# Ten inverse deviations of the last norms by ScalarE's square root and VectorE's reciprocal, with new orders and banks

### What does this kernel compute?

```python
def _layernorm(x, g, b):                      # EPS = 1e-05
    mu = jnp.mean(x, axis=-1, keepdims=True)
    var = jnp.mean(jnp.square(x - mu), axis=-1, keepdims=True)
    return (x - mu) * jax.lax.rsqrt(var + EPS) * g + b

def reference(x, adj, ...):                   # x: (16, 512, 128) f32, adj: (512, 512) i32
    x = norm(x + gnn(x, adj))                 # norm 0: two graph attentions, the first unmasked
    y = attend(x, w_qkv, adj)                 # 8 heads of 16 columns, masked by adj
    z = layernorm(x + y, ln1_g, ln1_b)        # norm 1
    f = relu(z @ w1 + b1) @ w2 + b2
    x = norm(x + layernorm(z + f, ln2_g, ln2_b))    # norm 2 inside, norm 3 outside
    return x
```

### Which lines change?

The ten parts named in `ROOT_BY_ACT` get their inverse deviation in another way: ScalarE takes `sqrt(var + eps)` (`deviation`), and VectorE takes the reciprocal right ahead of the scaling that needs it (`invert`). The other parts stay on GpSimd. The lists of calls of all engines and the table of banks are written anew; the diff below shows the functions, GpSimd's list, the start and the end of the others', and a stretch with eight added warm-up products. Also, `x_nat` of sample 1 is loaded ahead of that of sample 0, and all stores count on one semaphore.

```diff
--- before.py
+++ after.py
+ROOT_BY_ACT = ((0, 3, 1), (0, 3, 2), (1, 1, 1), (1, 1, 2), (1, 2, 0), (1, 2, 1), (1, 2, 2),
+               (1, 3, 0), (1, 3, 1), (1, 3, 2))
...
@@ -294,10 +299,17 @@
 
         def norm_steps(s, i, p, k):
 
-            def steps(r):
+            def steps(r, q):
+                if (r, i, q) in ROOT_BY_ACT:
+                    return 0
                 return 4 if (r, i) in SCALED_BY_ACT else 2
             parts = 1 if i == 0 else PARTS
-            return sum(parts * steps(r) for r in range(s)) + (0 if i == 0 else p) * steps(s) + k
+            return sum(steps(r, q) for r in range(s) for q in range(parts)) + sum(
+                steps(s, q) for q in range(0 if i == 0 else p)) + k
+
+        def roots_so_far(s, i, p):
+
+            return sum((r, j) == (s, i) and q <= p or j == i and r < s for r, j, q in ROOT_BY_ACT)
 
         def part_tiles(p):
...
@@ -572,42 +585,32 @@
             low_part(0, 0)
             stack(0, 0, 2)
             inverse_deviation(1, 0, 0)
+            add_bias2(1)
             stack(1, 1, 1)
             stack(1, 0, 2)
-            add_bias2(1)
             residual1(0, 0)
             inverse_deviation(0, 1, 0)
+            affine1(0, 0, 0)
             residual1(0, 1)
-            affine1(0, 0, 0)
+            affine1(0, 0, 1)
             residual1(0, 2)
             inverse_deviation(0, 1, 1)
-            inverse_deviation(0, 1, 2)
-            affine1(0, 0, 1)
             affine1(0, 1, 0)
             affine1(0, 1, 1)
+            inverse_deviation(0, 1, 2)
             inverse_deviation(0, 2, 0)
             affine1(0, 2, 0)
+            inverse_deviation(0, 3, 0)
             affine1(0, 2, 1)
             inverse_deviation(0, 2, 1)
             inverse_deviation(1, 1, 0)
-            inverse_deviation(0, 3, 0)
-            inverse_deviation(0, 3, 1)
             inverse_deviation(0, 2, 2)
             affine1(1, 0, 0)
             affine1(1, 0, 1)
-            inverse_deviation(1, 1, 1)
-            inverse_deviation(1, 1, 2)
             affine1(1, 1, 0)
+            affine1(1, 2, 0)
             affine1(1, 1, 1)
-            affine1(1, 2, 0)
-            inverse_deviation(1, 2, 0)
             affine1(1, 2, 1)
-            inverse_deviation(0, 3, 2)
-            inverse_deviation(1, 2, 1)
-            inverse_deviation(1, 2, 2)
-            inverse_deviation(1, 3, 0)
-            inverse_deviation(1, 3, 1)
-            inverse_deviation(1, 3, 2)
 
         @block.scalar
...
+            def deviation(s, i, p):
+
+                act.wait_ge(S[f"ln{i}_step"][s], count(f"ln{i}_step", s, 2 * T, 2 * TAIL_TILES[p][1]))
+                nc.scalar.activation(var[i][s][:, part_tiles(p)], mv[i][s][:, part_tiles(p), 1], ACT.Sqrt,
+                                     bias=eps_b[:, 0:1]).then_inc(S[f"ln{i}_root"][s], 1)
+
...
@@ -760,31 +769,31 @@
             load_first()
             relu_out1(0, 0)
             relu_out1(0, 1)
-            relu_out1(1, 0)
+            keep_rows()
             copy_h1(0, 0)
-            relu_out1(1, 1)
             factors1(0)
             copy_h1(0, 1)
+            relu_out1(1, 0)
+            relu_out1(1, 1)
             copy_h1(0, 2)
-            keep_rows()
             copy_h1(0, 3)
             positive1(0, 0)
             positive1(0, 1)
+            load_tables()
             elu_twice1(0, 0, 0)
+            positive1(0, 2)
             elu_twice1(0, 0, 1)
-            positive1(0, 2)
             positive1(0, 3)
             elu_twice1(0, 1, 0)
             elu_twice1(0, 1, 1)
+            copy_h1(1, 0)
             factors1(1)
-            load_tables()
...
@@ -882,10 +891,20 @@
             take_group(1, 3)
             copy_y1T(1, 0)
             relu_hid(1, 0)
+            deviation(1, 1, 1)
+            deviation(1, 1, 2)
+            deviation(0, 3, 1)
+            deviation(1, 2, 0)
             copy_y1T(1, 1)
+            copy_y1T(1, 2)
+            deviation(0, 3, 2)
             relu_hid(1, 1)
-            copy_y1T(1, 2)
+            deviation(1, 3, 0)
             relu_hid(1, 2)
+            deviation(1, 2, 1)
+            deviation(1, 2, 2)
+            deviation(1, 3, 1)
+            deviation(1, 3, 2)
 
         @block.vector
...
@@ -1146,10 +1166,21 @@
                 for t in range(lo, hi):
                     nc.vector.bn_aggr(mv[i][s][:, t, :], stat[i][s][:, t, :]).then_inc(S[step][s], 1)
 
+            def invert(s, i, p):
+
+                dve.wait_ge(S[f"ln{i}_root"][s], roots_so_far(s, i, p))
+                nc.vector.reciprocal(rstd[i][s][:, part_tiles(p)], var[i][s][:, part_tiles(p)]
+                                     ).then_inc(inverted, 1)
+                inverted_so_far[0] += 1
+                dve.wait_ge(inverted, inverted_so_far[0])
+
             def scale_half(s, i, p):
 
                 _, src, dst, signal = norms[i]
-                dve.wait_ge(S[f"ln{i}_rstd"][s], norm_steps(s, i, p, 3 if (s, i) in SCALED_BY_ACT else 2))
+                if (s, i, p) in ROOT_BY_ACT:
+                    invert(s, i, p)
+                else:
+                    dve.wait_ge(S[f"ln{i}_rstd"][s], norm_steps(s, i, p, 3 if (s, i) in SCALED_BY_ACT else 2))
                 for t in range(*norm_range(i, p)):
                     last = nc.vector.tensor_scalar(dst[s][:, t, :], src[s][:, t, :], mv[i][s][:, t, 0:1],
...
@@ -1169,7 +1200,10 @@
 
             def finish_half(s, p):
 
-                dve.wait_ge(S["ln2_rstd"][s], norm_steps(s, 2, p, 2))
+                if (s, 2, p) in ROOT_BY_ACT:
+                    invert(s, 2, p)
+                else:
+                    dve.wait_ge(S["ln2_rstd"][s], norm_steps(s, 2, p, 2))
                 dve.wait_ge(S["x1b_ready"][s], count("x1b_ready", s))
                 dve.wait_ge(S["weighted"][s], count("weighted", s, T, TAIL_TILES[p][1]))
...
@@ -1251,22 +1285,22 @@
 
             set_constants()
             prepare_fc()
+            column_masks()
             local_max1(0)
+            row_flags()
             arguments1(0)
-            column_masks()
+            prepare_hand()
             clamp1(0)
+            row_masks()
             weights1(0, 0)
             weights1(0, 1)
             weights1(0, 2)
             weights1(0, 3)
-            row_masks()
-            prepare_hand()
+            unmask_empty_rows()
             prepare_heads()
             normalise1(0, 0)
             normalise1(0, 1)
-            row_flags()
...
-            residual2(0, 0)
+            statistics(0, 2, 0)
             scale_half(0, 1, 2)
-            statistics(0, 2, 0)
+            normalise_heads(1, 0)
             weight_half(0, 0)
             mask_scores(1, 11)
             finish_half(0, 0)
+            mask_scores(1, 12)
+            statistics(0, 3, 0)
             residual2(0, 1)
-            mask_scores(1, 12)
-            normalise_heads(1, 0)
             normalise_heads(1, 1)
+            add_heads(1, 0)
             statistics(0, 2, 1)
-            add_heads(1, 0)
             statistics(1, 1, 0)
             weight_half(0, 1)
-            statistics(0, 3, 0)
             residual2(0, 2)
             finish_half(0, 1)
-            statistics(0, 3, 1)
             statistics(0, 2, 2)
             scale_half(1, 1, 0)
             weight_half(0, 2)
+            statistics(0, 3, 1)
+            finish_half(0, 2)
             scale_half(0, 3, 0)
-            finish_half(0, 2)
+            statistics(0, 3, 2)
             normalise_heads(1, 2)
             normalise_heads(1, 3)
             add_heads(1, 1)
+            add_heads(1, 2)
             statistics(1, 1, 1)
-            add_heads(1, 2)
             statistics(1, 1, 2)
             residual2(1, 0)
+            statistics(1, 2, 0)
             scale_half(1, 1, 1)
-            statistics(0, 3, 2)
             scale_half(1, 1, 2)
-            statistics(1, 2, 0)
+            weight_half(1, 0)
+            finish_half(1, 0)
             scale_half(0, 3, 1)
-            weight_half(1, 0)
+            statistics(1, 3, 0)
+            scale_half(0, 3, 2)
             residual2(1, 1)
+            scale_half(1, 3, 0)
+            residual2(1, 2)
             statistics(1, 2, 1)
-            finish_half(1, 0)
-            residual2(1, 2)
+            statistics(1, 2, 2)
             weight_half(1, 1)
-            statistics(1, 2, 2)
-            statistics(1, 3, 0)
             finish_half(1, 1)
             weight_half(1, 2)
+            finish_half(1, 2)
             statistics(1, 3, 1)
-            finish_half(1, 2)
-            scale_half(0, 3, 2)
             statistics(1, 3, 2)
-            scale_half(1, 3, 0)
             scale_half(1, 3, 1)
             scale_half(1, 3, 2)
 
...
             begin()
-            keep_busy(8, side("f1_rows", 0))
+            keep_busy(8, side("h1_0", 0))
+            spread_attention()
             hidden1(0, 0)
-            spread_attention()
             hidden1(0, 1)
+            spread_params()
+            node_scores1(0)
+            count_rows()
```

(192 more changed lines are left out.)

33 lines of the change are left out of this document (9 added, 24 removed), and 32 rows, old and new, of the table BANK.

### Where does the old version spend its time?

The page is one execution under the profiler, slowest core; times in us unless marked ns, Lnnn a source line. Parts: engine busy times, 40 slices in busy tenths (PEclk is TensorE's granted clock), DMA queues, the critical chain, the costliest instruction groups (busy, mean ns, idle before and its releaser), DMA issues.

```text
span 142.1 us, 2607 instructions; the slowest of 8 cores (139.6 to 142.1 us)
## 1 busy us (share of the span) xinstructions
PE 117.6 (83%) x885; PEld 82.9 (58%) x885; DVE 107.0 (75%) x299; ACT 79.0 (56%) x140; POOL 56.3 (40%) x102
## 2 busy tenths in 40 slices
PE   7899999999999987782669699998999999973600
PEld 7457788976688874432458455654756667642400
DVE  0043596858879689897956779899899789888783
ACT  3133142561629973243737979969799889531300
POOL 7993000300006330368840040350404851867872
PEclk9999959999999999999999999999999999997555
DMA  3998400000000000006810000482000000010002
GB/s 107 235 307 280 144 5 0 2 0 0 5 0 0 2 0 0 0 0 189 253 57 25 7 2 0 133 250 65 2 5 0 0 5 0 0 37 0 25 0 92
DMA packets 6081, 7.93 MB, mean 56 GB/s; under 512 B 689, under 2 KB 5169, under 8 KB 5810
## 3 DMA queue, kind: packets, MB, share of 16 engines
q1 hardware_dynamic: 5458, 6.82, 16.2%
q10 hardware_dynamic: 416, 0.40, 1.3%
q0 software_dynamic: 192, 0.52, 1.2%
HBM read 4.07 MB, written 0.52 MB: 32 GB/s over the span
## 4 chain that ended last, share of the span: by engine, by line
PE 44%; DVE 22%; POOL 10%; issue 10%; ACT 7%; DMA 3%; POOLq 1%; DVEq 0%
PE side L1540 7%; POOL rstd L515 5%; DVE probs L1198 4%; PE sc L1540 4%; PE side L1653 4%; PE sc L1640 3%; PE side L1445 3%; PE side L1520 3%; DMA W<-in_first_weights_dram 3%; DVE stat L1143 3%; PE side L1586 3%; PE sc L1520 2%; POOL var L510 2%; PE side L1512 2%; ACT probs L722 2%
## 5 line engine op out<-in xcount | busy, mean ns | idle before, releaser
L1640 PE MATMUL sc<-Qs,Ks 99*128 99x256 bf16 x128 | 23.2, 274 | 0.7 <-DMA Qs<-att 0.7
L1198 DVE TENSOR_TENSOR probs<-sc,neg_heads 128x1024 f32<-128x1024 f32 x18 | 21.6, 1221 | 1.8 <-PE sc L1640 1.6
L722 ACT ACTIVATE probs<-probs 128x1024 f32<-128x1024 f32 x18 | 18.8, 1054 | 3.7 <-DVE probs L1198 3.4
L1640 PEld LDWEIGHTS sc<-Qs,Ks 99*128 99x128 bf16 x128 | 11.4, 98 | 7.2 <-issue 2.4
L1653 PE MATMUL side<-probs,v 128*32 128x256 f32 x224 | 15.0, 385 | 0.4 <-ACT probs L722 0.3
L510 POOL TENSOR_SCALAR var<-mv 128x1 f32<-128x1 f32 (+2 forms) x20 | 4.9, 243 | 24.4 <-DVE mv L1147 24.3
L515 POOL TENSOR_TENSOR rstd<-var,minus_half 128x1 f32<-128x1 f32 (+2 forms) x20 | 13.7, 684 | 1.6
L722 ACT ACTIVATE probs<-sc 128x1024 f32<-128x1024 f32 x14 | 14.0, 1024 | 0.5 <-PE sc L1640 0.5
L1638 PE MATMUL sc<-neg_heads,ident_bf 128*128 128x256 bf16 x56 | 13.1, 273 | 1.2 <-ACT probs L722 1.2
L500 POOL TENSOR_TENSOR low<-low,neg_T 128x512 f32<-128x512 f32 x4 | 4.5, 1160 | 16.9 <-DVE low L1030 16.9
L460 POOL TENSOR_TENSOR pos<-pos,neg 128x512 f32<-128x512 f32 x3 | 4.0, 1318 | 17.8 <-ACT neg L654 17.8
(11 more groups left out here) (222 smaller groups left out, 274.7 us busy)
## 6 DMA issues: line engine op xcount, KB each, us to landing
Ks<-att SPq DMA_DIRECT2D x10, 128.0 KB, 2.4
Qs<-att SPq DMA_DIRECT2D x10, 128.0 KB, 3.1
probs<-in_adj_cols_dram SPq DMA_DIRECT2D x1, 1024.0 KB, 8.9
probs<-in_adj_rows_dram SPq DMA_DIRECT2D x1, 1024.0 KB, 11.4
xT<-in_x_cols_dram SPq DMA_DIRECT2D x2, 256.0 KB, 4.8
x_nat<-in_x_dram SPq DMA_DIRECT2D x2, 256.0 KB, 6.8
Wfc<-in_L_gnn_W_fc_dram ACTq DMA_DIRECT2D x1, 256.0 KB, 5.2
Qs<-att POOLq DMA_DIRECT2D x2, 128.0 KB, 3.1
```

Of the source, the lines that this page charges most:

```text
L722: nc.scalar.activation(probs[:, u % 2, e, :], src, ACT.Exp, scale=SCALE).then_inc(S["probs_ready"][s], 1)
L1198: nc.vector.tensor_tensor(probs[:, u % 2, e, :].rearrange("p (j i) -> p j i", i=HN), keys_of(sc[k % 2][:, :, :]), neg_heads[:, :, h * HN:( ...
L1640: last = nc.tensor.matmul(dst[:, j, :], Ks[s][:, g * GH + e, j * P:(j + 1) * P], Qs[s][:, g * GH + e, queries], start=not on_tensor(s, k), ...
```

### How fast was the old version?

| | before |
|---|---|
| time, median of 3 runs | 145.21 us (144.96 to 149.91) |
| the profiled execution: its time, its span | 143.9 us, 142.1 us |
| spans of the eight cores | 139.6 to 142.1 us |
| busy share: TensorE, VectorE, ScalarE, GpSimd | 83%, 75%, 56%, 40% |
| TensorE's granted clock, tenths, first seven of 40 slices | 9 9 9 9 9 5 9 |
| TensorE busy in 0 to 24, 24 to 48, 48 to 66 us | 22.2, 24.0, 13.0 us |
| VectorE and GpSimd busy in 120 to 142 us | 16.5, 15.3 us |
| share of the chain that ended last: TensorE, VectorE, GpSimd, ScalarE | 44%, 22%, 10%, 7% |

### What was expected?

The prediction took VectorE to set the pace in the last twenty microseconds. It added 0.5 us for the swap and took off 2.0 us for the new orders: 145.2 + 0.5 - 2.0 = 143.7 us, range 140.8 to 146.6.

### Faster or slower?

The edit cost 4.2% of the run time.

| | before | after |
|---|---|---|
| time, median (lowest to highest) | 145.09 us (143.96 to 149.91), 4 runs | 150.44 us (150.15 to 151.95), 4 runs |
| ratio after / before, 95% interval | | 1.042, [1.031, 1.052] |
| the profiled execution: its time, its span | 143.9 us, 142.1 us | 150.42 us, 148.6 us |
| spans of the eight cores | 139.6 to 142.1 us | 142.4 to 144.6 us on six, 148.5 and 148.6 us on two |
| busy: TensorE, VectorE, ScalarE, GpSimd | 117.6, 107.0, 79.0, 56.3 us | 126.2, 107.0, 82.6, 47.1 us |

GpSimd lost 9 us of work and VectorE gained none to speak of, yet TensorE was busy 8.6 us longer, with only 8 products more (893 against 885). In the last two experiments most executions, of the kernel before too, had cores at a granted clock of about 0.8, so those two have no ratio and are read from the cores above 0.9.

The account below looks back on a forecast made before the run.

Parts of the forecast that it names:

- 1.5 us of gain allowed for the head: First 48 us, TensorE: regrouping might restore full clock in the slice 17.8 to 21.3 us, worth about 1.8 us; 1.5 allowed.
- Its way to the slower side: Reciprocals on VectorE's path, table load delaying the feed-forward, clock falling as before: 148.3 us; slower by over 2%, chance 0.22.
- The swap by itself: Last twenty microseconds: ten inverse deviations moved to ScalarE and VectorE, 2.0 - 0.56 - 0.9, or +0.5 us.
- ten reciprocals: VectorE, near the end: ten added operations of 0.20 us each, 2.0 us on the engine that sets the end.
- The gain of 0.9 us: 0.45 us less from last aggregation to last scaling, and second sample's feed-forward beginning another 0.45 us sooner.
- The wait of 0.56 us for TensorE: VectorE's idleness near the end, said to take up three of the ten added reciprocals, 0.56 us.
- The new orders at the end, and between: Rewritten lists behind the head: fewer waits between, 0.5 us of gain allowed.
- The table load: ScalarE: one more load of 1.28 us, said to fit into 2.81 us of idleness before 130.01 us.

Follow-up runs that it names:

- the last two experiments: Read from cores above 0.9: changed kernel with the old head order, median span 139.75 us; kernel before with the swap, two square roots moved later, 141.6 us.

### Why was the prediction wrong?

**The main cause.** The change rewrote the head of TensorE's list: the one-row products that spread parameters over the partitions, and the two-column products of node scores and row counts, now stand ahead of most of the first layer's full products. On two of eight cores TensorE's clock was still at its lower level, 1.2 GHz, when the one-row products came, and stayed there until about 23 us: pairs of 128x512 products took 1.9 to 2.1 us instead of 1.0 us, and the first attention product started at 27.1 and 27.6 us. On the other six the clock fell to half at 13 to 15 us, behind some 3.6 us of narrow products and an idleness of 0.4 to 1.2 us on five of them and none on the sixth, and the first attention product started at 21.6 to 23.9 us, against 17.9 to 19.4 us before. The slowest core sets the time: 148.6 us of span against 142.1 us. With the spread of the attention vector alone put back behind the first full product, the ratio to the kernel before fell from 1.042 to 1.014; the same line moved the wrong way in the kernel before cost 1.5% in the three executions compared, more in the other two; with the whole head in the old order the cores of the changed kernel at a granted clock above 0.9 took 139.75 us in the median, 1.3 us less than those of the kernel before. So the loss is shown to be the head's. Of its two parts, that the order of this one line makes late cores more frequent is shown by moving it each way; it does not decide alone, as with the old head two of the eight profiled cores were late too, and why one core's clock is up in time and another's is not stays open. That the narrow products bring the later fall is read from the trace, and the attempt to hold the clock with 24 full products among them failed; with the whole old order six of eight heads were back at 17.9 to 19.5 us.

The Trainium skill ("TensorE: Matmul & The Clock Gate", section "Part 1: The HAM clock gate") puts it that "the default state is throttled, and activity releases the throttle", and that the moment varies from run to run. On the moment the traces agree: eight warm-up products took 1.01 us on some cores and 0.61 us on others at the same place in the list. On the release they do not in every case: a late core worked without a pause from 6.1 to 22.9 us at half the clock, and the measurement decides. The section also counts the ramp as under 1% of a typical kernel's span; here it cost the late cores 5.0 us of 148.6, 3.4%, and there too the measurement decides.

**The step that failed: 1.5 us of gain allowed for the head.** The prediction saw one slice of the kernel before at half the clock, priced full clock at 1.8 us, and took the regrouping of that stretch for a chance to get it back. The new head cost 3.2 us on a better core (22.1 against 18.9 us to the first attention product) and 8.2 us on a late one (27.1 us). The prediction never asked what the new order puts ahead of the products at which the clock used to rise, though the diff shows it: the spread of the attention vector moved ahead of the first product, and the spreads, node scores and row counts moved together. Its way to the slower side had the clock fall "as before" at 148.3 us; that the new order could keep it down from the start was not considered.

**The swap by itself, put at +0.5 us, was of the right sign and near the size, in part by luck.** With the swap alone made in the kernel before, its orders kept and the square roots placed late enough, the last stage (from the last attention product to the last scaling) grew from 15.3 to 16.0 us, +0.7 us. Its terms: ten reciprocals took 1.8 us of VectorE, where 2.0 us was taken. The gain of 0.9 us was sought half at the very end, half ahead of the feed-forward; there, the time from the last aggregation to the last scaling stayed at 1.25 us (1.20 us before) and fell to 0.57 us only under the new orders, but two waits of VectorE for GpSimd, 0.34 and 0.46 us, went away, 0.8 us. The wait of 0.56 us for TensorE, which was to take up three reciprocals, took up none: it stayed at 0.24 and 0.32 us, and went to 1.6 us when a square root stood ahead of a copy it had nothing to do with.

**The new orders at the end, and between, did better than forecast.** They turn the +0.7 us of the swap into -0.3 us (15.0 us of last stage), and in the changed kernel the stages between the head and the last attention product shrink by about 1.0 us, where 0.5 us was allowed: from 56.5 to 56.1 us up to the first scores and from 48.0 to 47.5 us behind them, on a typical core. Together that is about the 1.3 us that the core spans show once the head is in the old order, though in the profiled execution of that run the stretch to the first scores took 56.0 to 58.3 us, so the split is not shown there.

**The table load** was taken as hidden, and is: 1.28 us in an idle stretch, holding up the first square root by about 0.4 us behind its statistics, while VectorE's first reciprocal came only at 131.36 us. That it would wait behind the statistics and hold up the feed-forward, as on the prediction's way to the slower side, did not happen: it began at once behind the ReLU. The Trainium skill ("ScalarE: Activation LUTs", section "What ACT_TABLE_LOAD costs") gives about 1283 ns for the load, as measured here, and about as much again for a drain; here the ReLU ahead of it ended at 128.77 us, the load began at 128.79 and the first square root ran at 130.09: the load agrees, and no time for a drain shows on either side of it.

### What carries over to other kernels?

When a list of TensorE is reordered near its start, look core by core at the durations of equal products, not at busy shares: a core at half the clock is 100% busy. Here full products first behind the warm-up, with the one-row ones after them, made late cores rarer (nine of 32 core spans over 146 us fell to one) without ruling them out; try that order, and judge it by its slowest core over several executions, since which core starts late changes from run to run. In an engine that works through a list in order, a new small operation belongs behind every older one that is ready sooner, or it lends its own wait to them.

### What did the runs show that was not expected?

On a late core of the changed kernel TensorE worked without a pause from 6.1 to 22.9 us and stayed at half its clock. The granted-clock column does not show it: it reads 1.00 for the whole of the first 24 us on that core, and the late cores have the higher means, 0.935 and 0.949 against 0.914 to 0.926 on the others; in these traces only a fall that follows a rise appears, as the 0.52 from 12 to 16 us on a better core. There the four products of the first projection took 2.05 us, the same as on the late core at a recorded 1.00. The doubled duration of equal products is the sign to trust.
